# A fifth probability buffer and a longer distance between scores and values in a two-batch attention and soft-MoE kernel

## The chip, the core and the metric

The kernel runs on one core of a Trainium2 chip. The metric is the device time of one execution in microseconds. Three runs of the kernel before took 2979.48, 2986.91 and 2987.01 us; the median is 2986.91 us.

## What is computed

The block has two halves, each behind a layer norm whose scale and shift come from a conditioning vector: causal grouped-query attention with rotary positions, and a soft mixture of experts. The change touches the attention alone; its core is this:

```python
attn = jnp.einsum('bikgd,bjkd->bkgij', qg, k) * scale
causal = jnp.tril(jnp.ones((t, t), dtype=bool))
attn = jnp.where(causal, attn, jnp.finfo(dt).min)
p = jax.nn.softmax(attn.astype(jnp.float32), axis=-1).astype(dt)
out = jnp.einsum('bkgij,bjkd->bikgd', p, v).reshape(b, t, H * D)
return out @ Wo
```

There are 2 batches of 2048 tokens, 512 channels, 16 query heads of 32 channels and 4 key heads. After the attention the input is added back (`x + ga * attention`), which needs `x` a second time.

## The kernel before

The program has one instruction stream per engine, written out by hand, with semaphores between them. Each stream runs the two batches one after the other in four phases: input norm and transposes, projections and attention, output projection and second norm, mixture of experts. All engines meet at the end of a phase (`end_phase`).

The attention of a batch is cut into 320 units, 20 for each of 16 heads, numbered k = 0 to 19 within a head. A unit is up to 1024 columns of transposed scores: two key tiles of 128 against up to 512 queries. Units on the diagonal are narrower (896 or 384 columns). A unit passes four stations:

- `scores(u)` on TensorE (PE) writes the scores to one of two PSUM places.
- ScalarE (ACT) takes the exponential into `p32` (line 819), one of four float buffers, u % 4.
- The low half follows: the upper 16 bits of each probability are used as they lie in the buffer (`p_hi`), and a subtraction writes the rest to `p_lo` as fp16. GpSimd (POOL, line 667) does this for 14 of 20 units, VectorE (DVE, line 1186) for k = 2, 5, 8, 12, 15 and 18. In the last two heads POOL has 8 units of 20 and DVE 12. The table `ON_POOL` fixes this.
- `values(u)` on PE multiplies both halves with the values (line 1610) and sums into PSUM bank 4. It raises `pv_done`.

Here PE works in steps. Step u issues `scores(u + 2)`, which waits for the exponential of unit u, then two or so blocks of untransposed scores for the row maxima of the head two further on, and then `values(u - LAG)`, with LAG = 2. DVE reduces those blocks to maxima (line 1164); they lie in a ring of three PSUM banks, so PE waits for DVE when the ring is full. The exponential of unit u waits until `values(u - 4)` has freed its buffer, and that stands at the end of step u - 2.

At the end of a query block of 512, ACT copies the sums out of bank 4 (`evacuate`, line 808). At the end of a head DVE inverts the row sums (line 1174), and POOL adds the two halves and multiplies by the inverse (`normalise`, lines 652 and 655). The code places these by the unit before which they stand, and LAG is in each place:

```python
for n, j in ended(u - 2 - LAG):   # ACT: evacuate, before exponential u
for n, j in ended(u - 4 - LAG):   # DVE: sums_inverse, before unit u
for n, j in ended(u - 5 - LAG):   # POOL: normalise, before low half u
```

So POOL meets `normalise` of a head just before the low half of unit k = 6 of the next head. Every fourth head (4, 8, 12) DVE also splits the outputs of the finished group in two (lines 1205 and 1208), and PE transposes them; these are called group heads below, and heads 2, 3, 6, 7, 10, 11 and 13 plain heads. DVE ends each head with one small reduction (line 1170), which serves as a marker in the trace. Heads 14 and 15 have no row maxima to prepare.

During attention the input for the residual is loaded to `x_st` in one 2 MB transfer (line 479). `residual(t)` on POOL (line 684) uses it in the next phase. The second half of `x_st` lies over the end of `x_t`, the transposed input, which is read by the projections only.

Of the kernel before, what the change touches and what calls it, by code (L numbers as in the profile page):

```python
# [33 lines left out]
NCH = T // 512  # L34
LAG = 2
QC = T // 4
# [126 lines left out]
def program(nc, x, wq, bq, wk, bk, wv, bv, wo, gamma, beta, mu, scale, w1, b1, w2, b2, cond, wmod, cos_tab, sin_tab, out):  # L163
# [5 lines left out]
    with keep:  # L169
# [3 lines left out]
        def sem(name):  # L173
# [93 lines left out]

        p_hi = p32[:, :, :].bitcast(BF16)[:, :, 1:4 * BANK:2]
        ctx.close()
# [46 lines left out]

        ld_c, ld_small, ld_wmod, ld_mu, ld_x, ld_w, ld_xr, ld_parts, st_parts = (
            sem(n) for n in ("ld_c", "ld_small", "ld_wmod", "ld_mu", "ld_x", "ld_w", "ld_xr", "ld_parts", "st_parts"))
        ld_b2, b2_clear, b2_split = sem("ld_b2"), sem("b2_clear"), sem("b2_split")
# [83 lines left out]
        def _(sp):  # L403
# [30 lines left out]
            with sp.Fori(0, B) as b:  # L434
# [43 lines left out]
                stack_chunk(*before)  # L478
                load(x_st, x[b].rearrange("(t p) d -> p t d", p=P), ld_xr)
                for g in range(HKV):  # L480
                    for h in range(G):
                        if g * G + h + AHEAD - 1 < H:
                            maxima_stored(g * G + h + AHEAD - 1)
                        if g + 2 < HKV:
# [6 lines left out]
                            settle(sp)  # L491
                end_phase(sp, b, 1)

                def fetch_mu(e):
# [85 lines left out]
        def _(pool):  # L580
# [38 lines left out]
            with pool.Fori(0, B) as b:  # L619
# [38 lines left out]
                def attend():  # L658
                    for u in range(UT):
                        for n, j in ended(u - 5 - LAG):  # L660
                            if j == 3:
                                normalise(n)
                        if ON_POOL[u]:

                            w = width(UNITS[u % NU][1])
                            pool.wait_ge(exp_done, b * UT + u + 3)
                            pool.tensor_tensor(p_lo[:, u % 4, 0:w], p32[:, u % 4, 0:w], p_hi[:, u % 4, 0:w],  # L667
                                               ALU.subtract).then_inc(lo_pool, 1)
                    normalise(H - 1)
# [7 lines left out]
                end_phase(pool, b, 1)  # L677
                pool.wait_ge(ld_xr, (b + 1) * 16)
                settle(pool)

                def residual(t):

                    pool.wait_ge(y_done, b * NT + t + 1)
                    pool.tensor_tensor(xf[:, t, :], y_st[:, t % 4, :], x_st[:, t, :], ALU.add).then_inc(x1_done, 1)
# [49 lines left out]
        def _(act):  # L734
# [26 lines left out]
            with act.Fori(0, B) as b:  # L761
# [41 lines left out]
                def evacuate(n, j):  # L803

                    act.wait_ge(pv_done, b * UT + n * NU + LAST[j] + 5)
                    if j == 0:
# [4 lines left out]
                def attend():  # L811
                    for u in range(UT):
# [5 lines left out]
                        act.wait_ge(pv_done, b * UT + u + 1)  # L818
                        act.activation(p32[:, u % 4, 0:w], scores_of(u, w), ACT.Exp, scale=SM_SCALE).then_inc(exp_done, 1)  # L819
                        for kind, i in (ITEMS_AT[u - 1] if u else []):  # L820
# [171 lines left out]
        def _(dve):  # L992
# [106 lines left out]
            with dve.Fori(0, B) as b:  # L1099
# [76 lines left out]
                def attend():  # L1176
                    for u in range(UT):
# [4 lines left out]
                        if not ON_POOL[u]:  # L1182

                            w = width(UNITS[k][1])
                            dve.wait_ge(exp_done, b * UT + u + 3)
                            dve.tensor_tensor(p_lo[:, u % 4, 0:w], p32[:, u % 4, 0:w], p_hi[:, u % 4, 0:w],  # L1186
                                              ALU.subtract).then_inc(lo_dve, 1)
# [270 lines left out]
        def _(pe):  # L1458
# [43 lines left out]

            pe.sem_inc(pv_done, 4)
            late_r, last_r = pe.alloc_register("late"), pe.alloc_register("last")
            with pe.Fori(0, B) as b:
# [88 lines left out]
                def values(u):  # L1594
# [11 lines left out]
                    for kt, q0 in tiles:  # L1606
                        for qt in range(q0 // P, 4):

                            for part in (p_hi, p_lo):
                                mm = pe.matmul(ps[:, 4, qt * VW:(qt + 1) * VW], part[:, u % 4, at:at + P], v_stack[:, g, kt, :],  # L1610
                                               start=(kt == 0 and qt == 0 and part is p_hi),
                                               stop=(kt == 4 * j + 3 and part is p_lo), skip_group_check=True)
                            at += P
# [234 lines left out]
```

## Time and profile before

| | us |
|---|---|
| median of three runs | 2986.91 |
| lowest, highest | 2979.48, 2987.01 |
| the profiled execution | 2987.28 |
| its span | 2985.5 |
| attention of the first batch, in the span | 288.7 to 809.5 |
| attention of the second batch | 1719.0 to 2239.5 |

The profile shows one execution. Busy time counts instructions of an engine, and matmuls overlap in the record, so a busy PE may still be waiting for issue. Idle time before an instruction is put down to what released it. In rows of the order of time, an instruction that is blocked inside the engine counts as busy: its duration is longer.

### The profile page before, as it was taken

The page shows a single profiled execution, that of the slowest core. Times are in us where ns is not written, and L with a number is a line of the kernel's source. Part 1 is how long each engine was busy: PE and PEld are TensorE (multiplying, and loading weights), DVE is VectorE, ACT ScalarE, POOL GpSimd, SP SyncE. Part 2 cuts the span into 40 slices and gives each one's busy share as a digit, 9 for nine tenths or more (in the row PEclk, how much of TensorE's full clock was granted, in tenths as well). Part 3 has the DMA queues.
Part 4 walks back from the last instruction along what each step waited for, and adds up shares of the span by engine and source line. Part 5 has one row for each costly group of instructions (what it writes and reads, how often), then busy time and mean ns, then how long its engine had stood idle before and what let it go on. Part 6 is the DMA issues. An engine that isn't in the chain of part 4 may idle for free.

```text
span 2985.5 us, 57990 instructions
## 1 busy us (share of the span) xinstructions
PE 2483.4 (83%) x20992; PEld 1424.3 (48%) x21016; DVE 1865.8 (62%) x2802; ACT 1278.8 (43%) x1834; POOL 1336.3 (45%) x880
## 2 busy tenths in 40 slices
PE   6578888888735999999966888888874499999998
PEld 3434555555512555554433355555552255555544
DVE  3548999999685333333636789899977633333363
ACT  1131656655625444443212265656562534444321
POOL 0035888888662000004732489888875300000374
PEclk9579999999876999999987999999997599999999
DMA  4222000000010122223432210000001022221343
GB/s 172 95 94 91 14 13 18 7 2 2 5 64 31 65 75 75 74 75 99 150 117 88 75 48 13 13 13 2 2 2 67 13 80 75 75 75 68 93 137 114
DMA packets 110845, 178.32 MB, mean 60 GB/s; under 512 B 15813, under 2 KB 61894, under 8 KB 108774
## 3 DMA queue, kind: packets, MB, share of 16 engines
q1 hardware_dynamic: 110278, 170.38, 17.4%
q8 instruction: 178, 2.92, 0.4%
q10 hardware_dynamic: 288, 4.19, 0.3%
q14 instruction: 101, 0.83, 0.1%
HBM read 109.39 MB, written 65.01 MB: 58 GB/s over the span
## 4 chain that ended last, share of the span: by engine, by line
PE 47%; POOL 25%; issue 15%; DVE 7%; ACT 2%; DMA 1%; DVEq 1%; POOLq 0%; SPq 0%; ACTq 0%
POOL p_lo L667 19%; PE ps L1704 11%; PE ps L1727 11%; PE ps L1768 4%; PE ps L1771 4%; PE ps L1769 4%; PE ps L1717 2%; PE ps L1537 2%; PE ps L1677 1%; PE ps L1474 1%; POOL xf L690 1%; PE ps L1745 1%; PE ps L1546 1%; POOL cos L652 1%; PE ps L1751 1%
## 5 line engine op out<-in xcount | busy, mean ns | idle before, releaser
L667 POOL TENSOR_TENSOR p_lo<-p 128x1024 f16<-128x1024 f32 (+2 forms) x424 | 777.1, 1855 | 172.8 <-ACT p L819 171.2
L819 ACT ACTIVATE p<-ps 128x1024 f32<-128x1024 f32 (+2 forms) x640 | 569.5, 895 | 334.3 <-PE ps L1610 330.9
L1164 DVE TENSOR_REDUCE row_max<-ps 128x1 f32<-128x512 f32 (+2 forms) x1120 | 610.2, 599 | 76.2 <-PE ps L1549 44.8
L727 POOL TENSOR_TENSOR o_th<-o_th,token_max 128x512 f32<-128x512 f32 x128 | 189.2, 1504 | 932.1 <-ACT token_max L964 838.1
L1546 PE MATMUL ps<-k_stack,q_stack 96*128 96x512 f16 (+3 forms) x1280 | 391.9, 358 | 88.9 <-DVE row_max L1164 67.9
L1610 PE MATMUL ps<-v_stack,p 128*128 128x65 f16 x4352 | 365.4, 197 | 48.1 <-POOL p_lo L667 46.9
L1588 PE MATMUL ps<-q_stack,k_stack 97*128 97x512 f16 (+3 forms) x1280 | 373.2, 362 | 35.5 <-ACT p L819 30.2
L1610 PEld LDWEIGHTS ps<-v_stack,p 128*128 128x128 bf16 x4352 | 316.5, 100 | 106.0 <-POOL p_lo L667 65.1
L1610 PE MATMUL ps<-v_stack,p_lo 128*128 128x65 f16 x4352 | 364.0, 197 | 0.0
L1704 PE MATMUL ps<-xn_th,mu_ring 128*128 128x512 f16 x1024 | 327.2, 387 | 11.9 <-ACT o_th L914 7.6
L1186 DVE TENSOR_TENSOR p_lo<-p 128x1024 f16<-128x1024 f32 (+1 forms) x216 | 313.8, 1458 | 29.5 <-ACT p L819 29.5
L1354 DVE TENSOR_REDUCE half_max<-l_st 128x1 f32<-128x1024 f32 x64 | 78.1, 1220 | 398.0 <-ACT l_st L909 398.0
L1727 PE MATMUL ps<-xln_h,o_tl 128*128 128x512 f16 x1024 | 320.2, 379 | 0.0
L1610 PEld LDWEIGHTS ps<-v_stack,p_lo 128*128 128x128 f16 x4352 | 302.9, 100 | 21.6 <-issue 4.0
L1546 PEld LDWEIGHTS ps<-k_stack,q_stack 96*128 96x128 f16 x1280 | 121.6, 99 | 268.5 <-DVE row_max L1164 152.8
L1424 DVE TENSOR_TENSOR o_tl<-o_th 128x512 f16<-128x512 f32 x128 | 162.5, 1281 | 93.8 <-ACT o_th L944 84.0
L1704 PE MATMUL ps<-xn_tl,mu_ring 128*128 128x512 f16 x512 | 198.1, 387 | 0.0
L1727 PE MATMUL ps<-xln_l,o_tl 128*128 128x512 f16 x512 | 194.1, 379 | 0.0
L1769 PE MATMUL ps<-so_l,o_th 128*128 128x512 f16 x512 | 193.9, 379 | 0.0
L1768 PE MATMUL ps<-so_h,o_th 128*128 128x512 f16 x512 | 193.7, 378 | 0.0
L1771 PE MATMUL ps<-so_h,o_tl 128*128 128x512 f16 x512 | 192.9, 377 | 0.0
L944 ACT ACTIVATE o_th<-o_th 128x512 f32<-128x512 f32 x128 | 79.0, 628 | 231.4 <-POOL o_th L727 231.4
(234 smaller groups left out, 4066.2 us busy)
## 6 DMA issues: line engine op xcount, KB each, us to landing
logits_scratch<-l_st SPq DMA_DIRECT2D x64, 512.0 KB, 4.3
o_th<-logits_scratch SPq DMA_DIRECT2D x128, 256.0 KB, 3.0
w_sb<-in_L_ffn_W_dram SPq DMA_DIRECT2D x64, 256.0 KB, 2.8
q_stack<-qk_scratch SPq DMA_DIRECT2D x96, 128.0 KB, 2.8
qk_scratch<-o_tl SPq DMA_DIRECT2D x40, 256.0 KB, 2.2
mu_ring<-mu_scratch SPq DMA_DIRECT2D x32, 256.0 KB, 4.9
x_scratch<-xf SPq DMA_DIRECT2D x32, 256.0 KB, 2.0
xn_th<-x_scratch SPq DMA_DIRECT2D x8, 1024.0 KB, 8.5
```

What stands on the lines that cost most here:

```text
L667: pool.tensor_tensor(p_lo[:, u % 4, 0:w], p32[:, u % 4, 0:w], p_hi[:, u % 4, 0:w], ALU.subtract).then_inc(lo_pool, 1)
L819: act.activation(p32[:, u % 4, 0:w], scores_of(u, w), ACT.Exp, scale=SM_SCALE).then_inc(exp_done, 1)
L1164: dve.reduce_max(row_max[:, (w // NA + AHEAD) % 2, i, p:p + 1], ps[:, RING_BANK["unit", w], 0:cols], AX.X).then_inc(a_max, 1)
L1186: dve.tensor_tensor(p_lo[:, u % 4, 0:w], p32[:, u % 4, 0:w], p_hi[:, u % 4, 0:w], ALU.subtract).then_inc(lo_dve, 1)
L1546: mm = pe.matmul(ps[:, bank, 0:w], q_stack[0:SROWS, g % 2, h, i * P:(i + 1) * P], k_stack[0:SROWS, g, p * BANK:p * BANK + w], start=True, ...
L1588: mm = pe.matmul(ps[:, bank, col:col + QC - q0], k_stack[:, g, kt * P:(kt + 1) * P], q_stack[:, g % 2, h, j * QC + q0:(j + 1) * QC], start ...
L1610: mm = pe.matmul(ps[:, 4, qt * VW:(qt + 1) * VW], part[:, u % 4, at:at + P], v_stack[:, g, kt, :], start=(kt == 0 and qt == 0 and part is ...
L1704: mm = pe.matmul(ps[:, q, :], mu_ring[:, t % 3, left, k, :], right[:, k, q * BANK:(q + 1) * BANK], start=(m == 0), stop=(m == 3 * KT - 1))
L1727: mm = pe.matmul(ps[:, 6, :], num_t[:, r, left, a, :], (xln_h, xln_l)[right][:, a, :], start=(a == 0 and left == right), stop=(a == NT - 1 ...
L1768: pe.matmul(ps[:, t % NB, :], c_hi[:, r, at], so_h[:, e, :], start=(e == 0), stop=False)
L1769: pe.matmul(ps[:, t % NB, :], c_hi[:, r, at], so_l[:, e, :], start=False, stop=False)
L1771: pe.matmul(ps[:, t % NB, :], c_lo[:, r, at], so_h[:, e, :], start=False, stop=(e == E - 1))
```

## The change

There are five probability buffers instead of four, and `values` follows `scores` by three units instead of two beyond the two of lookahead (LAG = 3). The fifth buffer pair (4 KB of floats and 2 KB of low halves per partition) lies in the end of `x_t`, which is dead by then. That place is also under the second half of `x_st`, so the residual input is loaded in two halves: the first where it was, the second after the attention. Each half has its own semaphore, and POOL waits for the second before `residual(8)`. All the places that hold LAG move by one unit. The initial credit of `pv_done` is 5, so the exponential of unit u now waits for `values(u - 5)`.

```diff
-LAG = 2
+LAG = 3
+UR = 5
...
-        p_hi = p32[:, :, :].bitcast(BF16)[:, :, 1:4 * BANK:2]
+        spare = x_t[:, :, :].rearrange("p k t -> p (k t)")[:, 5 * 2 * BANK:8 * 2 * BANK]
+        p32_r = [p32[:, r] for r in range(4)] + [spare[:, 0:4 * BANK].bitcast(F32)]
+        p_lo_r = [p_lo[:, r] for r in range(4)] + [spare[:, 4 * BANK:6 * BANK].bitcast(FP16)]
+        p_hi_r = [p.bitcast(BF16)[:, 1:4 * BANK:2] for p in p32_r]
...
-                load(x_st, x[b].rearrange("(t p) d -> p t d", p=P), ld_xr)
+                load(x_st[:, 0:HT], x[b, 0:HT * P].rearrange("(t p) d -> p t d", p=P), ld_xr[0])
...
                 end_phase(sp, b, 1)
+                load(x_st[:, HT:NT], x[b, HT * P:T].rearrange("(t p) d -> p t d", p=P), ld_xr[1])
...
-                            pool.tensor_tensor(p_lo[:, u % 4, 0:w], p32[:, u % 4, 0:w], p_hi[:, u % 4, 0:w],
+                            pool.tensor_tensor(p_lo_r[u % UR][:, 0:w], p32_r[u % UR][:, 0:w], p_hi_r[u % UR][:, 0:w],
...
-                pool.wait_ge(ld_xr, (b + 1) * 16)
-                settle(pool)
...
+                    if t % HT == 0:
+                        pool.wait_ge(ld_xr[t // HT], (b + 1) * 16)
+                        settle(pool)
...
-                    act.wait_ge(pv_done, b * UT + n * NU + LAST[j] + 5)
+                    act.wait_ge(pv_done, b * UT + n * NU + LAST[j] + UR + 1)
...
-                        act.activation(p32[:, u % 4, 0:w], scores_of(u, w), ACT.Exp, scale=SM_SCALE).then_inc(exp_done, 1)
+                        act.activation(p32_r[u % UR][:, 0:w], scores_of(u, w), ACT.Exp, scale=SM_SCALE).then_inc(exp_done, 1)
...
-            pe.sem_inc(pv_done, 4)
+            pe.sem_inc(pv_done, UR)
```

The order moves in two places that matter below. The first is POOL's stream in head 2, units k = 1 to 7, without register instructions; lines 652 and 655 (658 and 661 after the change) are `normalise` of head 1, the others low halves. Before:

```order
L667 TENSOR_TENSOR p_lo<-p 128x384
L667 TENSOR_TENSOR p_lo<-p 128x1024
L667 TENSOR_TENSOR p_lo<-p 128x896
L652 TENSOR_TENSOR sin<-sin 128x16x32
L655 TENSOR_TENSOR o_sb<-sin,o_rec 128x16x32
L667 TENSOR_TENSOR p_lo<-p 128x1024
```

And now (the fifth buffer shows as `x_t`):

```order
L673 TENSOR_TENSOR p_lo<-p 128x384
L673 TENSOR_TENSOR p_lo<-p 128x1024
L673 TENSOR_TENSOR x_t<-x_t 128x896
L673 TENSOR_TENSOR p_lo<-p 128x1024
L658 TENSOR_TENSOR sin<-sin 128x16x32
L661 TENSOR_TENSOR o_sb<-sin,o_rec 128x16x32
```

The low half of unit 6 has moved ahead of `normalise`, which stands before unit 7.

The second is ACT's stream in head 1, units k = 2 to 6; line 808 (815 after the change) is `evacuate`, line 796 (803) the row of maxima, the others exponentials. Before:

```order
L819 ACTIVATE p<-ps 128x1024
L796 ACTIVATE max_t<-ps 16x128
L808 ACTIVATE cos<-ps 128x260
L819 ACTIVATE p<-ps 128x1024
L819 ACTIVATE p<-ps 128x896
L808 ACTIVATE sin<-ps 128x260
L819 ACTIVATE p<-ps 128x384
L819 ACTIVATE p<-ps 128x1024
```

And now:

```order
L826 ACTIVATE p<-ps 128x1024
L803 ACTIVATE max_t<-ps 16x128
L826 ACTIVATE p<-ps 128x1024
L815 ACTIVATE cos<-ps 128x260
L826 ACTIVATE x_t<-ps 128x896
L826 ACTIVATE p<-ps 128x384
L815 ACTIVATE sin<-ps 128x260
L826 ACTIVATE p<-ps 128x1024
```

Both evacuations have moved one exponential later; the second now stands directly before the exponential of unit 6.

## Rows read from the trace of the kernel before

**Rows 1.** Busy time by stage, the first batch's attention: PE, PEld, DVE, ACT, POOL.

```profile
core 0: us, PE busy (x) PEld busy (x) DVE busy (x) ACT busy (x) POOL busy (x), PEclk, DMA share, GB/s
288.70:809.50 520.80, 446.90 (x6135) 292.77 (x6135) 467.94 (x704) 313.89 (x411) 428.92 (x243) 0.95 0.05 13
```

**Rows 2.** The page: the chain that ended last, by line, and the costliest group.

```profile
POOL p_lo L667 19%; PE ps L1704 11%; PE ps L1727 11%; PE ps L1768 4%; PE ps L1771 4%; PE ps L1769 4%; PE ps L1717 2%; PE ps L1537 2%; PE ps L1677 1%; PE ps L1474 1%; POOL xf L690 1%; PE ps L1745 1%; PE ps L1546 1%; POOL cos L652 1%; PE ps L1751 1%
...
L667 POOL TENSOR_TENSOR p_lo<-p 128x1024 f16<-128x1024 f32 (+2 forms) x424 | 777.1, 1855 | 172.8 <-ACT p L819 171.2
```

**Rows 3.** Waits of the whole run: who waited for whom, us, times, longest.

```profile
PEld ps L1610 <- POOL p_lo L667: 65.1, 64, 3.8
```

**Rows 4.** DVE in order of time, start and us, heads 4 to 6.

```profile
455.23 0.22 DVE L1170 TENSOR_REDUCE neg_max<-row_max 128x16 f16<-128x64 f32 x1
...
488.03 0.22 DVE L1170 TENSOR_REDUCE neg_max<-row_max 128x16 f16<-128x64 f32 x1
...
494.34 0.77 DVE L1186 TENSOR_TENSOR p_lo<-p 128x384 f16<-128x384 f32 x1
...
498.21 2.10 DVE L1186 TENSOR_TENSOR p_lo<-p 128x1024 f16<-128x1024 f32 x1
...
503.48 1.16 DVE L1164 TENSOR_REDUCE row_max<-ps 128x1 f32<-128x384 f32 x2 [1.04 <-PE ps L1549]
...
506.04 1.38 DVE L1186 TENSOR_TENSOR p_lo<-p 128x1024 f16<-128x1024 f32 x1
...
510.53 1.57 DVE L1186 TENSOR_TENSOR p_lo<-p 128x1024 f16<-128x1024 f32 x1
...
519.17 0.22 DVE L1170 TENSOR_REDUCE neg_max<-row_max 128x16 f16<-128x64 f32 x1
```

**Rows 5.** POOL in order of time, head 6; two windows begin at 497.34.

```profile
497.34 1.89 POOL L667 TENSOR_TENSOR p_lo<-p 128x1024 f16<-128x1024 f32 x1
...
497.34 4.72 POOL L667 TENSOR_TENSOR p_lo<-p 128x1024 f16<-128x1024 f32 x2
...
502.03 3.53 POOL L667 TENSOR_TENSOR p_lo<-p 128x1024 f16<-128x1024 f32 x2
...
506.76 4.26 POOL L667 TENSOR_TENSOR p_lo<-p 128x1024 f16<-128x1024 f32 x2 [0.42 <-ACT p L819]
```

**Rows 6.** Busy time by stretch, heads 1 and 12: first and last of four.

```profile
336.50:339.90 3.40, 3.40 (x34) 2.13 (x31) 1.15 (x2) 0.67 (x2) 3.40 (x3) 0.50 0.00 0
...
698.30:701.70 3.40, 3.40 (x32) 2.07 (x29) 3.40 (x3) 0.82 (x2) 3.40 (x2) 0.50 0.00 0
```

**Rows 7.** DVE in order of time, heads 14 and 15.

```profile
769.03 1.09 DVE L1186 TENSOR_TENSOR p_lo<-p 128x896 f16<-128x896 f32 x1 [3.92 <-ACT p L819]
771.81 1.23 DVE L1186 TENSOR_TENSOR p_lo<-p 128x1024 f16<-128x1024 f32 x1 [1.69 <-ACT p L819]
...
797.95 1.23 DVE L1186 TENSOR_TENSOR p_lo<-p 128x1024 f16<-128x1024 f32 x1 [1.32 <-ACT p L819]
```

**Rows 8.** POOL in order of time, heads 14 and 15.

```profile
763.99 4.73 POOL L667 TENSOR_TENSOR p_lo<-p 128x1024 f16<-128x1024 f32 x2
770.06 0.83 POOL L667 TENSOR_TENSOR p_lo<-p 128x384 f16<-128x384 f32 x1 [1.35 <-ACT p L819]
...
792.81 4.50 POOL L667 TENSOR_TENSOR p_lo<-p 128x1024 f16<-128x1024 f32 x2
```

**Rows 9.** ACT in order of time, head 6.

```profile
492.45 0.39 ACT L808 ACTIVATE cos<-ps 128x260 f32<-128x260 f32 x1 [0.50 <-PE ps L1610]
...
493.88 1.02 ACT L819 ACTIVATE p<-ps 128x1024 f32<-128x1024 f32 x1 [0.65 <-PE ps L1610]
```

**Rows 10.** DMA issues: bytes, median us from issue to landing.

```profile
xn_tl<-in_L_attn_x_dram SPq DMA_DIRECT2D x2, 2048.0 KB, 8.1
```

**Rows 11.** POOL in order of time, first and ninth residual of the first batch.

```profile
821.88 1.15 POOL L684 TENSOR_TENSOR xf<-xn_th,xn_tl 128x512 f32<-128x512 f32 x1 [9.64 <-DVE xn_th L1238]
...
835.58 1.15 POOL L684 TENSOR_TENSOR xf<-xn_th,xn_tl 128x512 f32<-128x512 f32 x1 [0.57 <-DVE xn_th L1238]
```

More of the change, by code:

```diff
@@ L313, in program @@
         ctx.close()
-        ld_c, ld_small, ld_wmod, ld_mu, ld_x, ld_w, ld_xr, ld_parts, st_parts = (
-            sem(n) for n in ("ld_c", "ld_small", "ld_wmod", "ld_mu", "ld_x", "ld_w", "ld_xr", "ld_parts", "st_parts"))
+        ld_c, ld_small, ld_wmod, ld_mu, ld_x, ld_w, ld_parts, st_parts = (
+            sem(n) for n in ("ld_c", "ld_small", "ld_wmod", "ld_mu", "ld_x", "ld_w", "ld_parts", "st_parts"))
+        ld_xr = [sem(f"ld_xr_{r}") for r in range(2)]
         ld_b2, b2_clear, b2_split = sem("ld_b2"), sem("b2_clear"), sem("b2_split")
@@ L1185, in attend @@
                             dve.wait_ge(exp_done, b * UT + u + 3)
-                            dve.tensor_tensor(p_lo[:, u % 4, 0:w], p32[:, u % 4, 0:w], p_hi[:, u % 4, 0:w],
+                            dve.tensor_tensor(p_lo_r[u % UR][:, 0:w], p32_r[u % UR][:, 0:w], p_hi_r[u % UR][:, 0:w],
                                               ALU.subtract).then_inc(lo_dve, 1)
@@ L1607, in values @@
                         for qt in range(q0 // P, 4):
[L1609 to L1612, printed above, removed]
+                            for part in (p_hi_r[u % UR], p_lo_r[u % UR]):
+                                mm = pe.matmul(ps[:, 4, qt * VW:(qt + 1) * VW], part[:, at:at + P], v_stack[:, g, kt, :],
+                                               start=(kt == 0 and qt == 0 and part is p_hi_r[u % UR]),
+                                               stop=(kt == 4 * j + 3 and part is p_lo_r[u % UR]), skip_group_check=True)
                             at += P
```

## The prediction

> **What bounds the kernel now.** The change acts in the attention of the two batches, so I read the busy time by stage first. In the 520.8 us of the first batch's attention DVE is busy for 467.94 us (90%) and POOL for 428.92 us (82%) [rows 1]. PE's 86% says less, because its matmuls overlap. The chain of waits says more: its largest single line is POOL's low half, 19% of the span, and that group is idle for 172.8 us, nearly all of it waiting for exponentials [rows 2]. So POOL is on the chain but not full.
>
> The list of waits has the stall that the change reaches. PE's weight loads wait 65.1 us for POOL's low halves, 64 times, which is twice in each of 32 heads on average [rows 3]. They come where POOL runs `normalise`: the low halves of units 6 and 7 stand behind it, and PE, which works in order, stands before their values.
>
> The tempting sum is 65.1 us saved. The order of time in a plain head speaks against it. From one end marker of DVE to the next, head 6 takes 519.17 - 488.03 = 31.14 us [rows 4]. In it the low halves of DVE and POOL never run side by side. POOL's low half of unit 6 ends at 497.34 + 1.89 = 499.23. DVE's low half of unit 8 begins at 498.21 and ends at 500.31, 1.08 us after POOL's end. POOL's next one then ends at 497.34 + 4.72 = 502.06, so two that should take 2 x 1.89 took 4.72 us [rows 4, 5]. It is so again later: POOL ends at 506.76 + 4.26 = 511.02, and DVE's low half, begun at 510.53, ends at 512.10, again 1.08 us later. The two engines take turns, and together they are a line of their own that is occupied without a gap from 497.34 to 512.10 us in these rows: where POOL idles for 0.42 us before 506.76, DVE's low half of 506.04 is running. I read this shared line as what bounds a plain head; PE's stall lies beside it.
>
> **The extra unit of distance.** It adds no matmul, exponential or low half, and the exponential of unit u still waits for values that end in PE's step u - 2, since buffers and distance grow together. What changes is that each low half has one PE step more before its values are due. A step takes 31.14 / 20 = 1.56 us, and a stall is 65.1 / 64 = 1.02 us on average [rows 3], so I count PE's waits in heads 1 to 13 as gone. What does that give?
>
> *Plain heads (7 in each batch): 0.* With the stall gone, DVE no longer waits 1.04 us for PE at 503.48 [rows 4]. It would then come to the low half of unit 12 about 0.8 us early, near 505.2 (I leave 0.2 for PE's own step). But POOL's low half of unit 10 runs until 502.03 + 3.53 = 505.56 [rows 5], so DVE finishes 1.08 us after that, at 506.64, and not at 506.04 + 1.38 = 507.42. It reaches unit 15 at 510.53 - 0.78 = 509.75. POOL's low half of unit 14 began at 511.02 - 1.89 = 509.13 and holds until 511.02, so DVE ends at 512.10, as now. The lead is eaten within the head. POOL's own sequence has the same work in the same place: `normalise` and the low half of unit 6 only change places. The bounds are a gain of 1.04 us a head, if the lead could be kept, and a loss of 0.39 us a head (the rival of the evacuation, below). I take 0 because the rows put both ends at the same instant.
>
> The SBUF — State Buffer page of the Trainium skill, section "Who interferes with whom", has a rule for this: a VectorE instruction with two inputs in SBUF and a GpSimd instruction that reads SBUF exclude each other for the whole instruction. By that rule the plain heads give nothing; without it they would give 7 x 2 x 1.04 = 14.6 us. The trace agrees with the rule, with 1.08 us after the other's end twice.
>
> *Heads with a slow clock (4 in each batch): 1.66 us each.* In heads 1, 5, 9 and 12 the granted clock of PE is at the lower level, 1.2 GHz, for 3.4 us [rows 6], in a stretch that begins just as PE's second stall of the head ends. Head 5 takes 488.03 - 455.23 = 32.80 us, against 31.14 us for a plain head [rows 4]. If PE's idle time no longer gathers there, the clock should stay at 2.4 GHz; if it falls all the same, the added step of slack covers about as much. So I take the whole 1.66 us, with 0 as the lower bound: 4 x 1.66 = 6.6 us in a batch.
>
> *Group heads (4, 8, 12): 0 beside that.* DVE's two splits hold PE's ring there, not a low half. The bounds are the 1.04 us and 0.39 us of a plain head.
>
> *Heads 14 and 15: 1.9 us a batch.* Here PE waits longest, 3.8 us [rows 3], yet the shared line is nearly full as well. The gaps in which neither engine has a low half are 763.99 + 4.73 = 768.72 to 769.03 (0.31), 770.89 to 771.81 (0.92) and 797.31 to 797.95 (0.64) [rows 7, 8]. In each, both wait for an exponential that PE's stall has delayed. I take all three, 1.87 us; the least is 0, the most the 3.92 us that DVE waits.
>
> **The other edits cost nothing.** The second half of the residual input is loaded after the attention, on SP ahead of three weight transfers that have a whole phase to land. It must be there by `residual(8)`, which starts at 835.58. The barrier is passed before `residual(0)` at 821.88 [rows 11], so there are 13.7 us, against 8.1 us for a transfer of twice the size [rows 10]. Without that cover, the cost would be what it exceeds 13.7 us, twice. DVE's inverse moves by one unit and stays ahead of the `normalise` that needs it. The end of the attention, from the last exponential on, has the same low halves and one more group of values already due; I take 0.
>
> **Sum.** (6.6 + 1.9) x 2 = 17.0 us. The profiled execution took 2987.28 us, 0.4 us above the median of the runs, so 2987.3 - 17.0 = **2970 us**. With its own bounds this case runs from 2960 to 2980 us.
>
> **Rivals.**
>
> *The shared line is not the bound.* If the low halves yield more than I think (DVE gets its turn one low half earlier and keeps the lead), plain heads give their 1.04 us too: 2970.3 - 14.6 = 2956 us. Every stall returned in full would be 2987.3 - 65.1 = 2922 us. For it: POOL's group is idle 172.8 us [rows 2]. Against it: DVE's low half uses much of that idle time.
>
> *Nothing returns.* The clock still falls, in the same heads or others, and PE's waits only move to the ring of maxima. Only heads 14 and 15 gain: 2987.3 - 3.7 = 2984 us. For it: PE's idle time in a head does not shrink when the head's length stays, it is only spread.
>
> *Slower: the evacuation delays the exponential of unit 6.* ACT's first evacuation of a head, 0.39 us, now stands directly before that exponential, which ends at 493.88 + 1.02 = 494.90 [rows 9]. POOL now needs it at once, since the low half of unit 6 precedes `normalise`, and the line is free at 494.34 + 0.77 = 495.11 [rows 4]. It decides once the exponential ends later than 495.11, which is 0.21 us after today's end. Then each of 32 heads loses up to 0.39 us, 12.5 us, and with no gain elsewhere the time is 2999.8, say 3000 us. Against it: the values that this exponential waits for now belong to unit 1 (6 matmuls) and not to unit 2 (16), so it can start earlier.
>
> **How the numbers follow.** A measurement of this kernel can tell about 0.3%, 9 us, from no change. My forecast has a chance of 0.50, nearly all of it below 2978 us. The rival with more gain has 0.17, the one without gain 0.24, the slower one 0.09. So faster is 0.62, the same 0.29 (with a little of the forecast's upper end) and slower 0.09. The range from 2952 to 2988 us holds the forecast, the case without gain and most of the case with more; it leaves out the slower rival and a full return of the stalls.
>
> **What would show it.** PE's waits for POOL's low halves should drop from 65.1 us to under 20 us. A plain head should still take about 31.1 us between DVE's markers, and heads 5 and 9 should come down from 32.8 us to nearly that, with the clock up. DVE's wait of 1.04 us should vanish and its low halves of units 8 to 15 take longer by about as much. I am wrong if plain heads get shorter by more than 0.5 us (then the shared line was not the bound), or if POOL waits for the exponential of unit 6 (then the evacuation matters).

## The result, and the profile after

The changed kernel takes 2967.22 us (median of 4 runs, 2966.84 to 2968.03), the kernel before 2983.6 us beside it: a ratio of 0.9943, interval 0.9927 to 0.9959. The profiled span falls from 2985.5 to 2965.4 us, by 20.1 us. The forecast was 2970 us.

The page after, its chain and the two groups into which the low halves of POOL now fall (the fifth buffer shows as `x_t`):

```profile
POOL p_lo L673 13%; PE ps L1711 12%; PE ps L1734 11%; POOL x_t L673 5%; PE ps L1775 4%; PE ps L1778 4%; PE ps L1776 4%; PE ps L1724 2%; PE ps L1544 2%; PE ps L1553 1%; PE ps L1684 1%; DVE row_max L1171 1%; PE ps L1481 1%; POOL xf L697 1%; PE ps L1752 1%
...
L673 POOL TENSOR_TENSOR p_lo<-p 128x1024 f16<-128x1024 f32 (+2 forms) x312 | 579.6, 1871 | 129.8 <-ACT p L826 128.3
...
L673 POOL TENSOR_TENSOR x_t<-x_t 128x896 f16<-128x896 f32 (+1 forms) x112 | 201.9, 1803 | 8.9 <-ACT x_t L826 8.9
```

POOL's low halves still make 18% of the chain (19% before), with as much busy time and less idle time, 138.7 us for 172.8 [rows 2]. The list of waits after:

```profile
PEld ps L1553 <- DVE row_max L1171: 171.7, 231, 2.7
...
PEld ps L1617 <- POOL p_lo L673: 34.2, 32, 3.5
```

PE's wait for POOL fell from 65.1 us, 64 times, to 34.2 us, 32 times [rows 3]: one stall in place of two in nearly every head up to 13, 0.74 us at unit 7 (in heads 14 and 15 the longest stands at unit 8). Its wait for the ring of maxima rose at the same time, from 152.8 to 171.7 us, by 18.9 of the 30.9 us that the other fell.

DVE in order of time, heads 5 and 6:

```profile
452.59 0.22 DVE L1177 TENSOR_REDUCE neg_max<-row_max 128x16 f16<-128x64 f32 x1
...
484.24 0.22 DVE L1177 TENSOR_REDUCE neg_max<-row_max 128x16 f16<-128x64 f32 x1
...
494.62 1.21 DVE L1193 TENSOR_TENSOR p_lo<-p 128x1024 f16<-128x1024 f32 x1
...
500.01 1.29 DVE L1171 TENSOR_REDUCE row_max<-ps 128x1 f32<-128x512 f32 x2 [0.79 <-PE ps L1553]
501.22 1.96 DVE L1193 TENSOR_TENSOR p_lo<-p 128x1024 f16<-128x1024 f32 x1
...
506.44 2.20 DVE L1193 TENSOR_TENSOR p_lo<-p 128x1024 f16<-128x1024 f32 x1
...
515.71 0.22 DVE L1177 TENSOR_REDUCE neg_max<-row_max 128x16 f16<-128x64 f32 x1
```

POOL in order of time, head 6:

```profile
491.58 1.89 POOL L673 TENSOR_TENSOR p_lo<-p 128x1024 f16<-128x1024 f32 x1 [0.63 <-ACT p L826]
...
494.80 1.96 POOL L661 TENSOR_TENSOR w_l<-sin,o_rec 128x512 f32<-128x512 f32 x1
...
505.67 1.89 POOL L673 TENSOR_TENSOR x_t<-x_t 128x1024 f16<-128x1024 f32 x1
```

Head 6 now takes 515.71 - 484.24 = 31.47 us between DVE's markers, 31.14 before [rows 4]. The low halves of units 12 and 15 grew from 1.38 and 1.57 us to 1.96 and 2.20, but that of unit 8 fell from 2.10 to 1.21, so the three together grew by 0.32 us and not by about 1.04 us as forecast. Nor did DVE's wait for PE vanish: 0.79 us stay before 500.01. So this kernel gives DVE little lead for the turns to eat; the run `slack_with_inverse` below does. POOL's low half ends at 505.67 + 1.89 = 507.56 and DVE's at 506.44 + 2.20 = 508.64, 1.08 us later. Head 5 went from 32.80 to 484.24 - 452.59 = 31.65 us. Where its clock was at 1.2 GHz before, and in head 1 [rows 6], it stays at 2.4 GHz (busy time by stretch, columns as in rows 6):

```profile
333.00:340.00 7.00, 6.14 (x87) 3.70 (x85) 6.11 (x10) 3.98 (x6) 7.00 (x5) 1.00 0.01 2
465.00:472.00 7.00, 5.84 (x82) 3.54 (x82) 6.11 (x9) 3.81 (x5) 7.00 (x5) 1.00 0.01 2
```

Where the time of the first batch went, in us (the length of a head runs from its first weight load for values to that of the next head; the second batch is the same within 0.1 in the attention):

| | before | after | change | forecast |
|---|---|---|---|---|
| first exponential to first values | 5.96 | 7.12 | +1.16 | 0 |
| plain heads 2, 3, 6, 7, 10, 11, 13 | 217.32 | 218.47 | +1.15 | 0 |
| heads 1, 5, 9 | 97.81 | 94.36 | -3.45 | -5.0 |
| group heads 4, 8, 12 | 117.03 | 109.51 | -7.52 | -1.7 |
| heads 14, 15 | 52.49 | 49.69 | -2.80 | -1.9 |
| last values to first residual | 12.84 | 14.51 | +1.67 | 0 |

Head 0 adds 0.08. The sum is -9.7 us a batch; the phases outside give the other 0.3 us a batch.

Most of the gain is in the group heads. DVE in order of time in head 4, of the kernel before:

```profile
427.14 2.10 DVE L1186 TENSOR_TENSOR p_lo<-p 128x1024 f16<-128x1024 f32 x1
...
431.28 2.63 DVE L1205 CAST w_h<-o_sb 128x2048 f16<-128x2048 f32 x1
...
434.90 2.70 DVE L1208 TENSOR_TENSOR w_h<-o_sb,w_h 128x2048 f16<-128x2048 f32 x1
...
438.72 2.50 DVE L1186 TENSOR_TENSOR p_lo<-p 128x1024 f16<-128x1024 f32 x1
```

and after:

```profile
426.33 1.21 DVE L1193 TENSOR_TENSOR p_lo<-p 128x1024 f16<-128x1024 f32 x1
...
429.59 1.80 DVE L1212 CAST w_h<-o_sb 128x2048 f16<-128x2048 f32 x1
...
432.38 2.91 DVE L1215 TENSOR_TENSOR w_h<-o_sb,w_h 128x2048 f16<-128x2048 f32 x1
...
436.41 1.50 DVE L1193 TENSOR_TENSOR p_lo<-p 128x1024 f16<-128x1024 f32 x1
```

The same four instructions take 9.93 us before and 7.42 us after. They do no less work; they are blocked for less. POOL's order after explains it:

```profile
426.40 2.06 POOL L661 TENSOR_TENSOR o_sb<-sin,o_rec 128x512 f32<-128x512 f32 x1
428.42 1.89 POOL L673 TENSOR_TENSOR p_lo<-p 128x1024 f16<-128x1024 f32 x1
```

DVE's low half of unit 8 starts at 426.33, just ahead of the second half of `normalise` at 426.40, so now POOL is the blocked one (2.06 us for 1.06). The cast ends at 431.39, 1.08 us after POOL's low half at 430.31. The Trainium skill, SBUF — State Buffer, section "Who interferes with whom", says that issue order decides who blocks. The rows agree, with 0.07 us between the two starts.

The clock has a part in the group heads, too. PE is at 1.2 GHz in each of them, in head 4 for as long before as after (busy time by stretch, columns as in rows 6):

```profile
438.90:445.70 6.80, 6.44 (x51) 3.80 (x52) 5.19 (x7) 3.18 (x4) 3.13 (x2) 0.50 0.01 4
```

```profile
435.90:442.70 6.80, 6.75 (x50) 4.10 (x51) 4.33 (x7) 2.54 (x3) 6.40 (x4) 0.50 0.01 4
```

Head 4 became 1.60 us shorter (38.51 to 36.91 us) with the same 6.8 us of low clock, so that is what the turns are worth there. Head 8 has 3.4 us of it in place of 6.8 and gained 2.25 us, head 12 has 3.4 us in place of 10.2 and gained 3.67 us. If the turns give 1.60 us in each, some 2.7 of the 7.52 us go with the clock (an estimate).

### The profile page after: what moved, and what is told of

It is laid out like the page before. It is cut to its first block, busy times and chain, and to the rows that moved or that the text cites. A ratio compares the mean times of both kernels' runs of the same rounds, so it can differ in the third digit from the quotient of the medians.

```text
span 2965.4 us, 57998 instructions
## 1 busy us (share of the span) xinstructions
PE 2466.2 (83%) x20992; PEld 1417.7 (48%) x21016; DVE 1856.8 (63%) x2802; ACT 1280.1 (43%) x1834; POOL 1353.2 (46%) x880
## 4 chain that ended last, share of the span: by engine, by line
PE 49%; POOL 23%; issue 16%; DVE 7%; ACT 2%; DMA 1%; DVEq 1%; POOLq 0%; SPq 0%; ACTq 0%
POOL p_lo L673 13%; PE ps L1711 12%; PE ps L1734 11%; POOL x_t L673 5%; PE ps L1775 4%; PE ps L1778 4%; PE ps L1776 4%; PE ps L1724 2%; PE ps L1544 2%; PE ps L1553 1%; PE ps L1684 1%; DVE row_max L1171 1%; PE ps L1481 1%; POOL xf L697 1%; PE ps L1752 1%
## 5 line engine op out<-in xcount | busy, mean ns | idle before, releaser
L673 POOL TENSOR_TENSOR p_lo<-p 128x1024 f16<-128x1024 f32 (+2 forms) x312 | 579.6, 1871 | 129.8 <-ACT p L826 128.3
L826 ACT ACTIVATE p<-ps 128x1024 f32<-128x1024 f32 (+2 forms) x512 | 460.3, 902 | 281.4 <-PE ps L1617 278.6
L1553 PE MATMUL ps<-k_stack,q_stack 96*128 96x512 f16 (+3 forms) x1280 | 380.3, 354 | 111.8 <-DVE row_max L1171 92.2
L1617 PE MATMUL ps<-v_stack,p 128*128 128x65 f16 x3520 | 286.8, 195 | 24.3 <-POOL p_lo L673 23.5
L1193 DVE TENSOR_TENSOR p_lo<-p 128x1024 f16<-128x1024 f32 (+1 forms) x200 | 281.6, 1410 | 8.6 <-ACT p L826 8.5
L1617 PE MATMUL ps<-v_stack,p_lo 128*128 128x65 f16 x3520 | 286.0, 194 | 0.0
L1617 PEld LDWEIGHTS ps<-v_stack,p 128*128 128x128 bf16 x3520 | 248.7, 99 | 69.8 <-POOL p_lo L673 34.2
L1553 PEld LDWEIGHTS ps<-k_stack,q_stack 96*128 96x128 f16 x1280 | 119.4, 98 | 279.6 <-DVE row_max L1171 171.7
L1617 PEld LDWEIGHTS ps<-v_stack,p_lo 128*128 128x128 f16 x3520 | 237.2, 98 | 14.6 <-issue 2.2
L673 POOL TENSOR_TENSOR x_t<-x_t 128x896 f16<-128x896 f32 (+1 forms) x112 | 201.9, 1803 | 8.9 <-ACT x_t L826 8.9
```

Source lines behind the costliest of these rows:

```text
L673: pool.tensor_tensor(p_lo_r[u % UR][:, 0:w], p32_r[u % UR][:, 0:w], p_hi_r[u % UR][:, 0:w], ALU.subtract).then_inc(lo_pool, 1)
L826: act.activation(p32_r[u % UR][:, 0:w], scores_of(u, w), ACT.Exp, scale=SM_SCALE).then_inc(exp_done, 1)
L1193: dve.tensor_tensor(p_lo_r[u % UR][:, 0:w], p32_r[u % UR][:, 0:w], p_hi_r[u % UR][:, 0:w], ALU.subtract).then_inc(lo_dve, 1)
L1553: mm = pe.matmul(ps[:, bank, 0:w], q_stack[0:SROWS, g % 2, h, i * P:(i + 1) * P], k_stack[0:SROWS, g, p * BANK:p * BANK + w], start=True, ...
L1617: mm = pe.matmul(ps[:, 4, qt * VW:(qt + 1) * VW], part[:, at:at + P], v_stack[:, g, kt, :], start=(kt == 0 and qt == 0 and part is p_hi_r[ ...
```

## The experiments

Each ratio is to the kernel before, run on the same chip. Theory 1 is the shared line of POOL's and DVE's low halves; the main rival, theory 2, is PE's stall itself.

**Exchange alone** (`swap_alone`), four buffers, distance 2:

```diff
-                        for n, j in ended(u - 5 - LAG):
+                        for n, j in ended(u - 6 - LAG):
```

> The kernel before, with only `normalise` one unit later (before unit 7, as after the change; distance 2 and four buffers stay). Theory 1, the line that the low halves of POOL and DVE share bounds a plain head, and PE's stall lies beside it: the stall at unit 6 goes and the one at unit 7 grows to about the sum of both, plain heads stay at 31.1 us within 0.3, and the time stays within 5 us of before. Theory 2, PE's stall behind `normalise` sets the length of a head: the time falls by what the waits for POOL's low halves fall by (65.1 us before), so by 20 to 30 us if one stall of two is gone.

2998.16 us, ratio 1.0047 (1.0032 to 1.0061): slower. PE's waits fell from 65.1 us, 64 times, to 52.2 us, 35 times, and nothing was gained, which is against theory 2. Where the clock stays up, plain heads take 31.17 us (2, 6, 7), as theory 1 says. But the stall at unit 7 stayed at 1.05 us in 22 of 26 heads (2.07 us in the others) and did not grow to the sum of both, and the time is 12 us above before, not within 5. In the first batch heads 3 and 11 took 32.25 us and head 13 31.62 us (30.43 before), each with the clock at 1.2 GHz for 3.4 us, the group heads 38.99 to 39.77 us, and heads 14 and 15 some 2 us more together.

This run holds a natural experiment. DVE in order of time, the casts of head 4 in the first and in the second batch:

```profile
432.90 2.64 DVE L1205 CAST w_h<-o_sb 128x2048 f16<-128x2048 f32 x1
```

```profile
1869.19 1.80 DVE L1205 CAST w_h<-o_sb 128x2048 f16<-128x2048 f32 x1
```

The first head took 39.77 us, the second 36.95 us. The other four group heads had 2.63 us and took 38.79 to 39.74 us. The two of them that have the clock low for 6.8 us, as the second head has, took 38.99 and 38.79 us, so the order of turns is worth 1.8 to 2.0 us there.

**Distance alone, first try** (`slack_alone`), the changed kernel with `normalise` back before unit 6:

```diff
-                        for n, j in ended(u - 5 - LAG):
+                        for n, j in ended(u - 4 - LAG):
```

> The changed kernel, with only `normalise` put back before unit 6 (distance 3 and five buffers stay). Theory 1: the added distance alone keeps the clock up in heads 1, 5 and 9 and lets DVE reach the splits of the group heads early, so the gain stays: 2963 to 2971 us. POOL no longer needs the exponential of unit 6 before `normalise`, so plain heads should come back from 31.4 to 31.1 us (7 x 2 x 0.27 = 4 us less than the changed kernel). Theory 2: two stalls a head come back in part, and the time rises above that of the changed kernel by as much as the waits rise above 34.2 us.

2999.32 us, ratio 1.0038 (1.0023 to 1.0052): slower, and heads 2, 3, 6, 7, 10 and 11 take 32.7 to 33.0 us. Both theories missed, because the run made a wait of its own. From its list of waits:

```profile
POOL sin L658 <- DVE o_rec L1181: 28.9, 16, 1.9
```

and 29.6 us more on the other buffer. DVE's inverse stood where the change had put it, behind the low half of unit 5, and POOL waited nearly 2 us a head for it. POOL makes no low half meanwhile, and a plain head grows by 1.4 us: POOL's time does count.

**Distance alone, second try** (`slack_with_inverse`), with the inverse moved back too:

```diff
-                        for n, j in ended(u - 4 - LAG):
+                        for n, j in ended(u - 3 - LAG):
...
-                        for n, j in ended(u - 5 - LAG):
+                        for n, j in ended(u - 4 - LAG):
```

> The changed kernel with `normalise` back before unit 6, and this time DVE's inverse back before unit 5 with it (distance 3 and five buffers stay). In the run slack_alone POOL waited 1.85 us a head for DVE's inverse, so that run did not test the distance by itself. Theory 1, the distance alone brings the gain and the exchange of `normalise` and unit 6 is worth nothing: POOL's wait for the inverse is under 0.3 us, plain heads 31.1 to 31.4 us, heads 1, 5 and 9 no longer than those, 2960 to 2972 us. Rival: the exchange is needed as well, since it is the low half of unit 6 that comes late; then plain heads are above 31.5 us or the clock falls again, and the time is above 2975 us.

2978.63 us, ratio 0.9974 (0.9966 to 0.9983). From its list of waits:

```profile
PEld ps L1617 <- POOL p_lo L673: 13.2, 6, 2.8
```

In heads 1 to 13 PE no longer waits for POOL in any place, and plain heads 2, 3, 6, 7 and 11 still take 31.2 to 31.3 us against 31.14 us before. That is the plainest evidence that the stall was not their bound. Where it went shows in the busy time by stretch, head 6 between DVE's markers, before and here (columns as in rows 1):

```profile
488.03:519.17 31.14, 27.26 (x391) 17.77 (x388) 29.47 (x48) 19.01 (x25) 27.80 (x17) 1.00 0.06 15
```

```profile
487.61:518.81 31.20, 26.94 (x391) 17.85 (x388) 30.07 (x48) 19.07 (x25) 28.49 (x17) 1.00 0.06 15
```

DVE idles for 31.14 - 29.47 = 1.67 us before and for 31.20 - 30.07 = 1.13 us here, and its same 48 instructions take 0.60 us longer. So a lead arose and the blocked turns ate it, as the prediction has it. Heads 1, 5 and 9 came down to 31.2 us. But the group heads took 40.28, 39.05 and 39.03 us, their casts 2.63 us, so the time is above the range of theory 1; above 2975 us, as the rival had it, but not by its cause.

**Line relieved**, the kernel before (`line_relieved`) and the changed one (`line_relieved_distance_3`):

```diff
-                            w = width(UNITS[u % NU][1])
+                            w = width(UNITS[u % NU][1]) // (4 if u % NU in (13, 14, 16, 17) and u < (H - AHEAD) * NU else 1)
```

> The kernel before, where POOL makes the low halves of units 13, 14, 16 and 17 of heads 0 to 13 for the first quarter of their columns only; the rest of these low halves is left out. The stalls at units 6 and 7 stay in place. Theory 1: the shared line is relieved of about 4 x 1.3 = 5 us a head, and a head gets shorter until DVE, 90% busy, bounds it: 28.5 to 30.5 us between DVE's markers in a plain head, 25 to 60 us less in all. Theory 2, the stalls set the length: plain heads stay at 31.1 us within 0.3 and the time within 5 us of before.

2960.33 us, ratio 0.9913 (0.9899 to 0.9927). PE's waits stay at 65.9 us, both stalls in place, and a plain head takes 30.47 us. Theory 2 falls, and theory 1 holds, at the low end of its range: 5.5 us less of POOL a head shortened the head by 0.67 us only. Head 6 between DVE's markers:

```profile
480.39:510.86 30.47, 27.26 (x391) 17.76 (x388) 28.80 (x48) 19.03 (x25) 22.30 (x17) 1.00 0.05 16
```

DVE idles for 1.67 us as before, and its same 48 instructions take 28.80 us in place of 29.47, which is all that the head gained. So the line counts in a plain head by the time for which it blocks DVE, and that is little of what was taken from POOL.

> The changed kernel with the same work left out as in line_relieved (POOL makes the low halves of units 13, 14, 16 and 17 of heads 0 to 13 for the first quarter of their columns only). In line_relieved a plain head took 30.47 us with PE's two stalls still there. Theory 1, the shared line ate DVE's lead: with the line relieved the smaller stall pays now, and a plain head takes 29.3 to 30.2 us. Rival, DVE's own work is the next bound and the stalls never count: 30.4 to 30.8 us, as in line_relieved.

2938.62 us, ratio 0.9841 (0.9828 to 0.9853). Plain heads 2, 3, 6, 7 and 11 take 30.0 to 30.1 us, 0.4 us less than with distance 2 and in the range of theory 1, but not by its cause. In head 3 DVE idles for 1.72 us between its markers, no less than the 1.67 us with distance 2, and is busy for 28.39 us in place of 28.80: it is blocked for less, and no lead was kept.

**The evacuation** (`evacuation_in_four`):

```diff
-                    act.activation(o_un[n % 2][:, 4 * j:4 * j + 4, :], ps[:, 4, 0:4 * VW].rearrange("p (t n) -> p t n", t=4),
-                                   ACT.Copy).then_inc(o_evac, 1)
+                    pieces = 4 if j == 0 else 1
+                    for c in range(0, 4, 4 // pieces):
+                        step = act.activation(o_un[n % 2][:, 4 * j + c:4 * j + c + 4 // pieces, :],
+                                              ps[:, 4, c * VW:(c + 4 // pieces) * VW].rearrange("p (t n) -> p t n", n=VW), ACT.Copy)
+                    step.then_inc(o_evac, 1)
```

> The changed kernel where the first evacuation of each head, which stands before the exponential of unit 6, is made in four pieces of one query tile each instead of one of four. This makes it longer by some 0.3 to 0.8 us. If the wait of POOL for that exponential is what makes plain heads 0.27 us longer than before, they grow by about as much as the evacuation does (31.7 to 32.2 us) and the time by 7 to 20 us. If that wait lies beside the path, plain heads stay at 31.4 us within 0.1.

2968.89 us, ratio 0.9944 (0.9932 to 0.9957), the same as the change. In head 7 the changed kernel has, POOL in order of time,

```profile
522.89 1.89 POOL L673 TENSOR_TENSOR p_lo<-p 128x1024 f16<-128x1024 f32 x1 [0.48 <-ACT p L826]
524.74 1.29 POOL L658 TENSOR_TENSOR cos<-cos 128x512 f32<-128x512 f32 x1
526.11 2.06 POOL L661 TENSOR_TENSOR w_l<-cos,o_rec 128x512 f32<-128x512 f32 x1
```

and this run

```profile
521.76 1.89 POOL L673 TENSOR_TENSOR p_lo<-p 128x1024 f16<-128x1024 f32 x1 [0.66 <-ACT p L829]
523.62 1.29 POOL L658 TENSOR_TENSOR cos<-cos 128x512 f32<-128x512 f32 x1
524.98 1.92 POOL L661 TENSOR_TENSOR w_l<-cos,o_rec 128x512 f32<-128x512 f32 x1
```

The four pieces made the evacuation only 0.18 us longer (0.57 us for 0.39), less than I had assumed. POOL's wait grew by those 0.18 us, head 7 by 0.05 us (31.47 for 31.42, between DVE's markers): the blocked turn that follows got 0.14 us shorter. The seven plain heads got 0.09 us longer on average, so about half of that wait lies beside the path. Heads 14 and 15 of the first batch got 0.75 and 1.09 us longer, with the clock at 1.2 GHz for 6.8 us in each in place of 3.4 us.

**The split load** (`split_load_alone`), that edit alone on the kernel before:

```diff
-                load(x_st, x[b].rearrange("(t p) d -> p t d", p=P), ld_xr)
+                load(x_st[:, 0:HT], x[b, 0:HT * P].rearrange("(t p) d -> p t d", p=P), ld_xr[0])
...
                 end_phase(sp, b, 1)
+                load(x_st[:, HT:NT], x[b, HT * P:T].rearrange("(t p) d -> p t d", p=P), ld_xr[1])
```

> The kernel before, with only the load of the residual input split in two, the second half after the attention. Of the 22.3 us that the two attentions became shorter by, 2 us were given back behind them. If the second load gives it back, the time rises by 1 to 4 us here; if the clock at the start of the next phase gives it back, the time stays within 1 us of before.

2982.97 us, ratio 0.9993 (0.9984 to 1.0002): no change. What the changed kernel gives back behind the attention shows in the busy time by stretch. The first matmuls of the output projection, after and before:

```profile
808.00:811.20 3.20, 2.88 (x7) 1.07 (x9) 0.00 (x0) 1.23 (x1) 0.00 (x0) 0.50 0.49 159
```

```profile
818.00:821.80 3.80, 2.51 (x12) 1.30 (x14) 0.69 (x1) 2.18 (x2) 0.00 (x0) 1.00 0.41 131
```

After the change the clock is still at 1.2 GHz when these matmuls begin. In this run the first residual comes 12.85 us after the last values in the first batch and 14.53 us in the second, so either can happen with the split load. The clock tells the two apart: it comes back to 2.4 GHz 8.7 us after the last values in the first batch and 16.0 us after them in the second.

**The exchange in the group heads alone** (`exchange_in_group_heads`), on top of `slack_with_inverse`:

```diff
                         for n, j in ended(u - 4 - LAG):
-                            if j == 3:
+                            if j == 3 and n % G != G - 1:
+                                normalise(n)
+                        for n, j in ended(u - 5 - LAG):
+                            if j == 3 and n % G == G - 1:
                                 normalise(n)
```

> The kernel of slack_with_inverse, with `normalise` of heads 3, 7 and 11 alone back before unit 7, as the change has it, so the exchange happens in the group heads 4, 8 and 12 only. There these heads took 40.28, 39.05 and 39.03 us, in the changed kernel 36.91, 36.26 and 36.34 us, and the traces show the turns dealt otherwise: in the changed kernel DVE's low half of unit 8 runs before the second half of `normalise` (1.21 us in place of 2.1) and its first split takes 1.80 us in place of 2.63, with POOL blocked in its stead. Theory, the group heads gain because the exchange deals the turns so that POOL is blocked and not DVE, which is the longer of the two there: group heads 36.2 to 37.2 us, the other heads as in slack_with_inverse (31.2 to 31.3 us), about 17 us less than its 2978.6, so 2958 to 2965 us. Rival, the gain comes from the stall that the whole chain of heads has lost or from the clock: group heads stay at 39 to 40 us and the time within 4 us of 2978.

2959.61 us, ratio 0.9918 (0.9903 to 0.9933). All six casts take 1.80 or 1.81 us, the group heads of the first batch 36.31, 36.00 and 36.73 us, the others from head 1 to 11 31.2 to 31.6 us. The theory holds: in the group heads the order of turns brings the gain. Part of it comes by the clock: heads 4 and 8 have it low for 3.4 us in place of the 10.2 and 6.8 us of `slack_with_inverse`. Head 12 has 6.8 us in both and became 2.30 us shorter, so that much is the turns alone.

**Filling the gaps of the line** (`normalise_one_head_later`):

```diff
+        LATE_AT = (3, 6)
+        def one_head_later(n):
+            return n % G != G - 1 and n + 2 < H - AHEAD
...
+                        n, k = divmod(u, NU)
+                        if k in LATE_AT and n >= 2 and one_head_later(n - 2):
+                            (add_parts, scale_sum)[LATE_AT.index(k)](n - 2)
```

> The changed kernel with `normalise` of heads 0, 1, 2, 4, 5, 6, 8, 9 and 10 one head later and in two pieces: the sum of the two halves before unit 3 (written to its place in the output, so that the buffer is free for the next evacuation), the scaling there before unit 6. In the changed kernel neither POOL nor DVE has a low half for 1.37 us just before unit 3 of a plain head, and POOL waits 0.48 us before unit 6. Theory 1, the shared line is the bound, so work moved into its gaps shortens the head: PE's stall at unit 7 goes in these heads and they take 30.0 to 30.8 us in place of 31.42, 2940 to 2958 us in all. Rival, the ring of maxima and DVE's own work bound the head by now: plain heads stay at 31.2 us or more and the time within 5 us of the changed kernel's 2967.

2956.82 us, ratio 0.9905 (0.9891 to 0.9919), the upper end of what theory 1 said. POOL in order of time, head 7:

```profile
510.18 1.28 POOL L665 TENSOR_TENSOR w_l<-sin 128x512 f32<-128x512 f32 x1
512.70 1.89 POOL L688 TENSOR_TENSOR p_lo<-p 128x1024 f16<-128x1024 f32 x1 [1.23 <-ACT p L842]
514.55 1.68 POOL L688 TENSOR_TENSOR x_t<-x_t 128x896 f16<-128x896 f32 x1
516.19 1.36 POOL L672 TENSOR_TENSOR w_l<-w_l,o_rec 128x512 f32<-128x512 f32 x1
```

The sum lies in the gap before unit 3, and heads 2, 3, 7 and 11 take 30.5 to 30.6 us in place of 31.3 to 31.4. Heads 6 and 10 lost it again: 32.10 and 32.48 us, and in the second batch heads 2 and 3 as well (32.12 and 32.01 us). In head 6 the granted clock averages 0.53 between 491.4 and 494.7 us, so it was at 1.2 GHz for nearly all of that.

**Heads 14 and 15 on DVE** (`tail_on_dve`), on the changed kernel:

```diff
-ON_POOL = [(u % 10 not in (2, 5, 8) if u < (H - AHEAD) * NU else u % 5 in (1, 3)) for u in range(UT)]
+ON_POOL = [u % 10 not in (2, 5, 8) and u < (H - AHEAD) * NU for u in range(UT)]
```

> The changed kernel where DVE makes all low halves of heads 14 and 15 (POOL made 8 of 20 there). Theory, the shared line bounds these heads too, and a turn of DVE costs 1.1 us where one of POOL costs 1.75 to 1.89: the heads come down from 26.4 and 23.3 to 20 to 23 us each, PE's waits of 3.4 us for POOL's unit 8 go, and the time falls by 8 to 16 us to 2951 to 2959. Rival, DVE with 20 low halves in a row is the longer engine there: 24 us or more a head and no gain.

2942.56 us, ratio 0.9871 (0.9856 to 0.9886), more than the theory said. DVE in order of time, head 14:

```profile
763.39 4.48 DVE L1193 TENSOR_TENSOR p_lo<-p 128x1024 f16<-128x1024 f32 x4
```

A turn takes 4.48 / 4 = 1.12 us. In the changed kernel POOL needs 4.50 us for two in such a head, with a turn of DVE between them (POOL in order of time):

```profile
783.63 4.50 POOL L673 TENSOR_TENSOR p_lo<-p 128x1024 f16<-128x1024 f32 x2
```

Heads 14 and 15 take 22.20 and 19.46 us, 8.0 us a batch less. The clock no longer falls in them (3.4 us at 1.2 GHz in each in the changed kernel), and no run sets that apart from the shorter turns. The other 8 us of the two spans' difference lie behind the attention: from the last residual to the next batch's first exponential 853.8 us pass in place of 857.6, and as much less at the end. The clock is low there for 150.7 us in place of 164.7, and at the end for 92.8 in place of 103.5, so that part goes with the clock, and the theory had no term for it.

**Two versions of both** (`later_and_tail`, `exchange_and_tail`): the edit of `tail_on_dve` on top of `normalise_one_head_later` and of `exchange_in_group_heads`.

> The kernel of normalise_one_head_later together with tail_on_dve. The two touch different heads, so if the shared line is what both relieve their gains add: 2957 less the gain of tail_on_dve over the changed kernel, by the theory 2941 to 2949 us. The rival says no more than normalise_one_head_later alone, 2953 to 2960 us.

2938.79 us, ratio 0.9860 (0.9845 to 0.9875): 18.0 us below `normalise_one_head_later`, but only 3.8 us below `tail_on_dve`, whose interval overlaps. In the heads the gains added: heads 14 and 15 take 41.65 us, as in `tail_on_dve`, and the attention of the first batch, first exponential to last values, is 5.3 us shorter than there (495.7 for 501.0). What did not come along is the part behind the attention: the stretch from the last residual to the next batch is 3.5 us longer (857.3 for 853.8), with the clock low for 164.5 us as in the changed kernel.

> The kernel of exchange_in_group_heads together with tail_on_dve. The two touch different heads. If each head keeps the length that it had there, heads 14 and 15 take 41.7 us in place of 50.2, twice, and the time is 2959.6 - 17 = 2943 us, down to 2935 us if the phase behind the attention is also shorter, as it was in tail_on_dve; that would equal or beat the 2938.8 us of later_and_tail. Rival, as in later_and_tail the gains don't add: 2946 us or more.

2944.30 us, ratio 0.9856 (0.9840 to 0.9872), between what the two expected. The intervals of these two versions overlap almost wholly.

## Why the prediction came out

Set beside each other, PE's waits for POOL and the time do not go together:

| | PE's wait for POOL, us | ratio |
|---|---|---|
| kernel before | 65.1 | 1 |
| `swap_alone` | 52.2 | 1.0047 |
| the change | 34.2 | 0.9943 |
| `slack_with_inverse` | 13.2 | 0.9974 |
| `line_relieved` | 65.9 | 0.9913 |

*What bounds the kernel.* "PE's stall lies beside it" was right for plain heads, and the full return of 65.1 us rightly left out. "This shared line as what bounds a plain head" was right only as far as the line blocks DVE: 5.5 us taken from it gave 0.67 us, which I had not worked out.

*Plain heads, 0.* They got 0.16 us longer on average, between the bounds: head 13 is 0.41 us shorter, and the other six are 0.26 us longer each. Of these, 0.16 us are there with the distance alone and 0.10 us come with the exchange. I can't say from what. The step behind the 0 came about otherwise than I wrote. I had DVE gain a lead and lose it in units 12 and 15; in the changed kernel DVE still waits 0.79 us for PE, and its turn of unit 8 got shorter by most of what the other two grew.

*PE's waits gone, under 20 us.* This step failed: 34.2 us stayed, 17.9 us of them in heads 1 to 13. I counted a step of 1.56 us against an average stall of 1.02 us, but the two stalls of a head come one behind the other, 0.71 us at unit 6 and 1.05 us at unit 7, 1.76 us together. And with the exchange POOL waits for the exponential of unit 6 first, and the low half of unit 7 comes behind that and behind `normalise`: 0.74 us stay there. The distance without the exchange does clear heads 1 to 13; its 13.2 us are in heads 14 and 15.

*Heads with a slow clock, 1.66 us.* Mis-sized: heads 1, 5 and 9 gave 1.15 us each. The clock stayed up as forecast, but they came down to the longer plain head. The count of four heads a batch was too low: the trace of the kernel before has the clock at 1.2 GHz in the group heads, too, for 6.8 us in each beside the 3.4 us in head 12, and for 3.4 us each in heads 14 and 15. PE's stalls alone do not make it fall: in `line_relieved` they all stay, and the clock stays up in heads 1, 5 and 9 of the first batch (30.47 to 30.66 us). Nor does its fall belong to those heads: in `split_load_alone`, which leaves the attention as it was, heads 5 and 9 of the second batch take 31.15 and 31.32 us and head 10 takes 32.50 us.

*Group heads, 0 beside the clock.* The step that failed most: -7.5 us a batch, not -1.7. I wrote that "DVE's two splits hold PE's ring there", and did not ask what holds the splits. They wait in the same line, and DVE's blocked time is on the path there: 1.6 to 2.3 us a head where the clock is low for as long, and more where the clock then falls for less. Neither the distance alone nor, in five of six heads, the exchange alone deals the turns that way; both together do.

*Heads 14 and 15, 1.87 us.* They gave 2.80 us. That the line holds time there was right: `tail_on_dve` gets 8 us a batch out of these heads, the clock's part in it included. Which part of the 2.80 us is the three gaps, no run shows.

*The other edits.* The split load costs nothing, as worked out. Not counted were the longer start, 1.16 us a batch for the added step, and the matmuls behind the attention that meet a clock still low, 1.67 us.

*The slower rival.* POOL does wait for the exponential of unit 6 (0.63 us in head 6). ACT in order of time:

```profile
490.20 0.39 ACT L815 ACTIVATE cos<-ps 128x260 f32<-128x260 f32 x1 [0.51 <-PE ps L1617]
490.48 1.02 ACT L826 ACTIVATE p<-ps 128x1024 f32<-128x1024 f32 x1
```

Its mechanism came about, but not its price: in `evacuation_in_four` the blocked turn behind the wait took most of it up again, and 0.18 us more of evacuation cost a plain head 0.09 us on average.

So the forecast of 2970 us was near in part by luck: too large a term for heads 1, 5 and 9 and too small ones for the group heads and the last heads offset each other, with losses of 1.16, 1.15 and 1.67 us a batch that it had not seen. It was also counted from the profiled execution, whose span fell by 20.1 us against 17.0 forecast; the medians fell by 16.4 us.

## What to carry to other kernels

Where two engines exclude each other on a resource, lay out their turns and ask at each meeting which of them is blocked, and whether that one is on the path: here the same instructions in another order of turns gave 1.6 to 2.3 us a group head, at the same clock. A stall that can be named and counted is not yet a cost; a run that relieves the other suspect and leaves the stall in place tells in one step. Split an engine's share of a stretch into idle time and blocked time: a lead that turns into blocked time shows as the one falling and the other rising. And where turns are the bound, give the work to the engine whose turn is shorter.

## What the runs showed of the hardware

The cast of 2048 floats to fp16 on DVE, which has a single input, is blocked by POOL as well: 1.23 us behind the attention with POOL idle, 1.80 and 2.63 us beside POOL's low halves, and in the rows above its end is 1.08 us behind POOL's. The section "Who interferes with whom" of SBUF — State Buffer in the Trainium skill lists casts among the instructions that can take the shared pair, and the rows agree.

A blocked instruction needs less than a whole duration after the hand-over: DVE's low half ends 1.08 us after POOL's (1.21 to 1.23 us when free). DVE's share of the line is cheaper than POOL's, 1.12 us for a low half in a row of four against 1.89 us.
